# Attention on eight cores: stores issued later, a projection moved ahead, and spare matmuls in the first 35 steps

### What does this kernel compute?

```python
q = jnp.einsum('oc,bct->bot', Wq, target) + bq[None, :, None]
k = jnp.einsum('oc,bcs->bos', Wk, source) + bk[None, :, None]
v = jnp.einsum('oc,bcs->bos', Wv, source) + bv[None, :, None]
...
dot = jnp.einsum('bhdt,bhds->bhts', q, k) / math.sqrt(HEAD_DIM)
dot = mask * dot - (1.0 - mask) * NEG
amap = jax.nn.softmax(dot, axis=-1) * mask
out = jnp.einsum('bhts,bhds->bhdt', amap, v)
...
x = x + jnp.tanh(g_xattn[1]) * _L1_xattn_ref(_layernorm(x, axis=-1), ctx_2048, ...)
```

### Which lines change?

The store of a finished group moves by 12 steps: for the first four groups from the seventh step of unit 2g + 7 to the third of unit 2g + 9, for the fifth behind the loop. The queries of the second batch are projected before the first score, all 12 matmuls in a row. And each of the first 35 steps (19 + 16) gets one matmul between the score and the exponent, 128 x 128 by 512 columns from operands of the projection, written to a bank (`psO`) that nothing reads until the outputs overwrite it.

```diff
-                    if i == 6 and e % 2 == 1 and 3 <= e // 2 < BY_DMA + 3:
-                        store(e // 2 - 3)
+                    if i == 2 and e % 2 == 1 and 4 <= e // 2 < BY_DMA + 4:
+                        store(e // 2 - 4)
...
+            for g in range(UNITS // 2 - 4, BY_DMA):
+                store(g)
             ffn["sync"](sp)
...
+            def filler(n):
+
+                if n == 0:
+                    pe.wait_ge(qraw_ok, 1)
+                pe.matmul(psO[:], m["w_hi"][:, 0, 0, 0:P], m["zhi"][:, 0, :], start=True, stop=True)
+
             moe["tensor"](pe)
             pe.wait_ge(s["hid_ok"], FC * MU)
             for r in range(2):
                 project_values(pe, psV[r], m, 1, r).then_inc(vpiece_ok, 1)
+            pe.wait_ge(s["x2_ok"], T)
+            pe.wait_ge(s["zlo2_ok"], KC)
+            for j in range(KC):
+                project_queries(pe, psQ[j], m, 1, j).then_inc(qpiece_ok, 1)
             for n in range(8 * UNITS + BEHIND):
...
-                if n in (2, 5):
-                    if n == 2:
-                        pe.wait_ge(s["x2_ok"], T)
-                        pe.wait_ge(s["zlo2_ok"], KC)
-                    project_queries(pe, psQ[n // 3], m, 1, n // 3).then_inc(qpiece_ok, 1)
+                if n < BEHIND + 8 * 2:
+                    filler(n)
                 if n >= BEHIND:
                     exponents(n - BEHIND)
```

### Where does the old version spend its time?

How to read it: one execution, slowest core, us unless ns; L and a number is a source line. 1 busy time by engine, 2 the same in 40 slices (tenths; PEclk the granted TensorE clock), 3 DMA queues, 4 the chain that set the end, 5 groups by cost and what they waited for, 6 DMA issues and landing times.

```text
span 429.5 us, 5278 instructions; the slowest of 8 cores (420.6 to 429.5 us)
## 1 busy us (share of the span) xinstructions
PE 371.1 (86%) x1692; PEld 251.4 (59%) x1692; DVE 274.7 (64%) x462; ACT 175.4 (41%) x318; POOL 165.1 (38%) x152
## 2 busy tenths in 40 slices
PE   1596786777999999999999779999999899759796
PEld 1495675765688888888887634333332332348584
DVE  4585999887733646271448579668665762577672
ACT  2153301026331342242321348658565657716170
POOL 5458487515801212130311571011434264245831
PEclk9998699589999999999999885689958869969999
DMA  5899677222576263520413584355646640264131
GB/s 145 190 196 289 187 224 173 64 84 75 158 285 178 87 222 94 202 75 0 103 64 112 186 242 124 98 138 136 172 107 163 196 107 26 89 237 140 57 146 50
DMA packets 27925, 60.36 MB, mean 141 GB/s; under 512 B 5100, under 2 KB 5356, under 8 KB 27126
## 3 DMA queue, kind: packets, MB, share of 16 engines
q1 hardware_dynamic: 26026, 55.20, 44.2%
q10 hardware_dynamic: 1872, 4.82, 3.7%
HBM read 50.49 MB, written 9.08 MB: 139 GB/s over the span
## 4 chain that ended last, share of the span: by engine, by line
PE 53%; DVE 8%; DMA 5%; issue 4%; POOL 4%; SPq 1%; ACT 1%; DVEq 0%; ACTq 0%; POOLq 0%
PE att_psO L1311 7%; PE att_psS L1387 6%; DMA att_qk<-att_mrow 4%; PE moe_psD L768 3%; PE att_psB L1352 3%; PE moe_psD L767 3%; PE moe_psD L769 3%; DVE att_nmax L1426 3%; PE moe_psG L767 3%; PE moe_psG L768 3%; PE moe_psU L769 3%; PE moe_psG L769 3%; PE moe_psU L768 3%; PE moe_psU L767 3%; POOL cwb L661 2%
## 5 line engine op out<-in xcount | busy, mean ns | idle before, releaser
L1426 DVE TENSOR_REDUCE att_nmax<-att_psS 128x1 f32<-128x512 f32 x128 | 78.8, 693 | 34.6 <-PE att_psS L1387 34.2
L1292 ACT ACTIVATE att_pt<-att_psB 128x512 f32<-128x512 f32 x128 | 68.6, 589 | 38.4 <-PE att_psB L1352 29.9
L1387 PE MATMUL att_psS<-att_qk 52*128 52x512 f32 x128 | 60.6, 560 | 7.5 <-DMA att_qk<-gu_lo 2.3
L390 PE MATMUL mix_psY<-mix_kv,mix_skew 128*128 128x288 f32 (+3 forms) x256 | 54.5, 379 | 14.6 <-DMA mix_skew<-taps_pad 6.8
L1352 PE MATMUL att_psB<-att_qk 52*128 52x512 f32 x128 | 61.2, 556 | 2.1 <-DMA att_qk<-att_mrow 1.6
L390 PEld LDWEIGHTS mix_psY<-mix_kv,mix_skew 128*128 128x128 f32 x256 | 48.2, 227 | 21.1 <-issue 10.3
L1387 PEld LDWEIGHTS att_psS<-att_qk 52*128 52x128 f32 x128 | 25.1, 220 | 46.1 <-DVE att_nmax L1426 23.5
L670 POOL TENSOR_TENSOR moe_hid<-moe_hid,cwb 128x512 f32<-128x512 f32 x12 | 19.0, 1590 | 82.4 <-DVE moe_hid L895 60.6
L895 DVE TENSOR_TENSOR moe_hid<-moe_psU,moe_act_g 128x512 f32<-128x512 f32 x15 | 10.3, 690 | 49.2 <-issue 30.4
L1311 PE MATMUL att_psO<-att_pt,att_va 128*32 128x512 f32 x224 | 38.3, 814 | 0.5 <-ACT att_pt L1292 0.5
L726 ACT ACTIVATE moe_act_g<-moe_psG 128x512 f32<-128x512 f32 x15 | 8.9, 597 | 58.6 <-PE moe_psG L769 58.6
(11 more groups left out here) (280 smaller groups left out, 836.4 us busy)
## 6 DMA issues: line engine op xcount, KB each, us to landing
mix_skew<-taps_pad SPq DMA_DIRECT2D x32, 256.0 KB, 6.1
gu_raw<-in_moe_gu SPq DMA_DIRECT2D x4, 1536.0 KB, 7.2
ffn_gu_raw<-in_ffn_gu SPq DMA_DIRECT2D x16, 256.0 KB, 4.0
ffn_gu_raw<-in_ffn_gu SPq DMA_DIRECT2D x8, 512.0 KB, 5.6
moe_dn_raw<-in_moe_dn SPq DMA_DIRECT2D x5, 768.0 KB, 4.8
att_qk<-att_lay SPq DMA_DIRECT2D x16, 208.0 KB
att_qk<-att_lay SPq DMA_DIRECT2D x30, 104.0 KB
cwb<-cw_rows SPq DMA_DIRECT2D x12, 256.0 KB
```

Source lines behind the costliest of these rows:

```text
L390: mm = pe.matmul(psY[h % 4][:, lag * PAIRS:LB * PAIRS], skew[:, h % SKEWS, lag * P:(lag + 1) * P], kv[:, g % 2, h % QUAD, 0:LB - lag, :].r ...
L1292: act.activation(pt[:, e % PTS, k, j, :], psB[(8 * e + i) % 3][:], ACT.Exp).then_inc(exp_ok, 1)
L1387: pe.matmul(psS[n % 3][:], rows_of(j)[:, u % SLOTS, 0, k * P:(k + 1) * P], rows_of(j)[:, u % SLOTS, 1, :], start=True, stop=True).then_inc ...
L1426: dve.tensor_reduce(nmax[:, u % 2, j, k:k + 1], psS[n % 3][:], AX.X, ALU.max, negate=True).then_inc(max_ok, 1)
```

### What were the times without the change?

| | us |
|---|---|
| median of 3 runs | 437.26 (437.04 to 449.01) |
| profiled execution, its own time | 431.27 |
| its span, slowest core (core 5) | 429.5 |
| spans of the eight cores | 420.6 to 429.5 |
| mean granted TensorE clock of the cores | 0.895 to 0.911 |
| first to last score matmul | 243.5 to 352.8 |
| TensorE busy over the span | 371.1 (86%) |
| VectorE, ScalarE, GpSimd busy | 274.7, 175.4, 165.1 |

### What did the forecast say?

At half clock VectorE was taken to set the attention step, with the slow clock costing time from 270 us. 437.3 less 3.4 (bundles), 1 (short steps) and 0.5 (stores) gave about 432.5 us, 8 times in 10 between 425 and 439.

### Did it help?

New time over old: 1.0578, so slower.

The changed kernel is slower: 468.63 us median of 4 runs (459.33 to 479.21) against 437.15 us for the kernel before, measured beside it. The ratio is 1.0578, with a 95% interval of 1.0388 to 1.0768. Medians in this document hold some runs in which cores of one die were disturbed; ratios leave them out. The profiled execution took 461.69 us, its slowest core 460.0 us. The mean span of the eight cores rose from 424.5 to 454.5 us, by 29.9 us.

The account below looks back on a forecast made before the run.

Parts of the forecast that it names:

- A spare costs 0.25 us and fits into a step of 0.60 us that VectorE sets: Attention steps: 35 spare matmuls at 0.25 us, about 9 us in all, fit beside score and exponent without lengthening the step.
- The spare work may keep the clock at 2.4 GHz: Attention steps up to step 35: if the spare matmuls hold the full clock, output bundles and short steps between them gain.
- At half clock VectorE, not TensorE, set the step before: Kernel before, 265 to 270 us: clock 0.50, yet VectorE busy 4.88 of 5.00 us, so it sets the pace.
- The first two output bundles gain 3.4 us: First two bundles of output matmuls: 1.85 instead of up to 3.57 us each at full clock, 2 x 1.7 us.
- Moved projections and later stores are worth 0 to 1 us: Projections moved into a TensorE gap give about nothing; stores issued later, away from copies of the maxima, give 0 to 1 us.
- The other side: Attention steps: clock falls anyway, spares cost about 0.45 us and part score from exponent; 16 steps add about 7 us, 444 us.

### Why was the prediction wrong?

The kernel was forecast at 432.5 us, a little faster; it measured 1.0578 times the time before, 29.9 us more in the mean span of the cores. The main cause is the 35 full-height spare matmuls set one by one between 52-row matmuls: without them, and with the two other parts of the change kept, the kernel took 430.85 us against 433.93 us of the kernel before. In what follows, a step holds one score matmul and, from the 20th step on, one exponent matmul, both 52 rows high; full height is 128 rows. The stretch is the time from the first score to the first output matmul, mean of the eight cores: 28.0 us before, 59.3 us after, and 26.4 us without the spares. Point by point:

- **A spare costs 0.25 us and fits into a step of 0.60 us that VectorE sets.** This is the step that failed. The price was read from twelve full-height matmuls behind one another. Among 52-row matmuls each spare is a hand-over to full height and back, each matmul then starting 0.42 to 0.43 us after the last at the full clock and 0.72 us at half. So a step of score and spare is 0.85 or 1.44 us, never 0.60. That it is the height is shown by spares of 52 rows with the same 512 columns, which cost 6.4 us of stretch where the full-height ones cost 32.9; that it is a price per hand-over, by spares of 64 columns, which still cost 20.9 us of stretch, and by the same 35 in runs of eight, which cost 13.5 us. The Trainium skill, "TensorEngine Tiling (Array Packing)", section Key Properties, says that "Mode switching requires drain". These traces agree: the weight load of each matmul began only when the matmul of the other height had streamed, and each hand-over cost 0.29 us at half clock (0.72 less the 0.43 of streaming) and 0.20 us at the full one (0.43 less 0.23).
- **The spare work may keep the clock at 2.4 GHz.** It did not. With one spare a step the granted clock fell to 0.50 at 249 us on the slowest core and stayed there until 310 us, past the last spare; on the seven others it was 0.50 as well, from a few us behind the first spare on. The profile had TensorE busy all that time, but each of these matmuls is 0.79 us long in it, where one that follows its like at that clock starts 0.43 us after it. With two spares a step the clock was 1.00 throughout and the kernel took 445.29 us, faster than with one. An estimate of the clock's share: the stretch with two spares, 45.7 us, less 35 x 0.23 us for the second one is 37.7 us, what one spare at full clock would take. The other 21.6 of 59.3 us are then the half clock, and 11.3 us above the 26.4 us without spares are hand-overs and columns. The half clock costs this only where the spares are in: without them the clock was 0.50 for most of the stretch too. No kernel ran one spare at full clock through the stretch, but the first steps of the changed kernel did, at 0.85 us a step, which fits the 1.09 us of a step with two, less 0.23.
- **At half clock VectorE, not TensorE, set the step before.** Right: without the spares the clock is 0.50 there too, with VectorE busy 4.88 of 5 us; and in the kernel before the scores began 0.60 us apart at the full clock as well. It also says that there was little to win before the output matmuls even if the clock had risen.
- **The first two output bundles gain 3.4 us.** They gained nothing. On the slowest core they took 3.62 and 3.43 us, where the kernel before took 3.62 and 3.04: the clock came back only after the first and fell again during the second. The size was off too: 3.57 us is the time of a later bundle, at 322 us, and was taken for both. As means of the eight cores the timelines have 3.41 and 2.35 us before and 3.39 and 2.30 us after, against 1.92 us for a bundle at the full clock, so in the mean at most 1.9 us was to be won. With two spares a step, and the full clock up to step 35, the first bundle did come down to 2.44 us.
- **Moved projections and later stores are worth 0 to 1 us.** Undersized: together they gave 0.57% (0.23 to 0.91%), about 2.5 us. Without the spares the first score starts 1.2 us later than before, the stretch is 1.6 us shorter, and the time from the first to the last output matmul 1.9 us shorter; and exponents waited 2.7 us for maxima, summed over eight cores, instead of 12.3. Which of the two parts earned how much was only argued from where they act.
- **The other side, held against the forecast: clock low, score and exponent parted, 444 us.** The mechanism was named and the size was off four times over, 7 us against some 30. It charged only the 16 steps with exponents, and only the streaming, 0.43 to 0.45 us. The 19 steps before them lost up to 0.84 us each too (1.44 less 0.60), and every hand-over at half clock adds 0.29 us. What it lacked was a look at the price of a spare in its place.

The Trainium skill, "TensorE: Matmul & The Clock Gate", in its part on the clock gate, says that the gate follows how busy the array has been. By that rule added matmuls should raise the clock; of the two kernels here, the one with two spares a step agrees (1.00), and the one with a single spare stayed at 0.50.

### What carries over to other kernels?

A matmul's price is read among the neighbours it will have: alone between matmuls of another height it cost 0.43 us here at the full clock and 0.72 us at half, where in a row of its like it cost 0.23 and 0.43. Added work was cheaper at the height of what surrounds it (6.4 us of stretch) or in runs (13.5 us) than one by one (32.9 us), but no form of it measured here made the kernel faster than leaving it out, and the only one that held the clock, two a step, cost 19.3 us. The granted clock, not the busy share, tells whether such work did its task. A bundle of changes should be priced part by part: two parts of this one gained 0.57% and the third lost some ten times as much.

### What did the runs show that was not expected?

Doubling the useless work made the kernel faster, 461.69 to 445.29 us, since the clock went from 0.50 to 1.00 in those steps. And 35 spares of an eighth of the columns cost nearly two thirds of what full ones cost (20.9 of 32.9 us). Why one full-height matmul a step does not hold the clock while two do is left open here beyond that observation.
